# Routed expert rows: gate and factor applied per row, added straight into the output, and the routing reordered

## The edit

The residual x1 is written to the output tensor itself, and gb is spread over a tensor gb_dram with a row for each token. For each block, beside the factors, the rows of gb are gathered; VectorE multiplies the block's output rows by both in one operation (before: ScalarE, by the factor alone), and the scatter adds them to the output. The zeroed sum, its read back and the last stage are gone. GpSimd's program is written out for all 39 blocks, without the gate operations. In the routing, ScalarE makes four of every eight isrow matrices (a square of the difference, then relu of one minus it), and VectorE's low parts of the first weights stand behind part of the factor work. Table loads of ScalarE are drawn forward by two one-element operations, and the zeroing of psO stands earlier.

```diff
@@ attention @@
+            act.wait_ge(setup, 3)
+            nc.scalar.activation(warm[:], eps[:], ACT.Exp)
             for w in ALL:
                 body(w)
...
                 if 1 <= w.b <= B:
-                    sp.dma_start(sum_dram.rearrange("(b g p) d -> b p g d", b=B, p=P)[w.b - 1], zero[:].rearrange(
-                        "p (a d) -> p a d", a=1).to_broadcast([P, TPB, D])).then_inc(zero_st, 16)
+                    sp.dma_start(gb_dram[(w.b - 1) * S:w.b * S, :], m6[0, w.b - 1, GB:GB + 1, :].to_broadcast([S, D])).then_inc(gb_st, 16)
...
+                if w.proj == TPB:
+                    dve.wait_ge(a_v, TPB + 1)
+                    for n in range(2):
+                        ins = nc.vector.memset(psO[n][:], 0.0)
+                    ins.then_inc(o_zero, 1)
                 if w.norm is not None:
                     low_qk(w.norm)
...
-            dve.wait_ge(a_v, TPB + 1)
-            for n in range(2):
-                ins = nc.vector.memset(psO[n][:], 0.0)
-            ins.then_inc(o_zero, 1)
@@ experts, sync @@
-            sp.dma_start(X1[:], rows(x1_dram)).then_inc(s_x1, 16)
             blocks(sp, body)
-            out_v = rows(out.rearrange("b s d -> (b s) d"))
-            for v in range(2):
-                sp.wait_ge(s_ys[v], 16 * RC * ((BLOCKS + 1 - v) // 2))
-            for g in range(ENDS):
-                sp.dma_start(ya[:, g * END:(g + 1) * END, :], rows(sum_dram)[:, g * END:(g + 1) * END, :]).then_inc(f_sum[g], 16)
-            for g in range(ENDS):
-                sp.wait_ge(f_x, g + 1)
-                sp.dma_start(out_v[:, g * END:(g + 1) * END, :], X1[:, g * END:(g + 1) * END, :]).then_inc(s_out, 16)
-            sp.wait_ge(s_out, 16 * ENDS)
@@ experts, scalar @@
+            act.wait_ge(l_place, 1)
+            for c in range(LISTS):
+                if c >= 2:
+                    act.wait_ge(l_sum, c - 1)
+                for k in range(ROWS_ACT):
+                    n, t = (c * LIST + k) // NT, (c * LIST + k) % NT
+                    ins = nc.scalar.activation(away[:, c % 2, k, :], K.upto16[:], ACT.Square, bias=nplace[:, n, t:t + 1])
+                ins.then_inc(l_away, 1)
+                act.wait_ge(l_away, c + 1)
+                nc.scalar.activation(isrow[:, c % 2, 0:ROWS_ACT, :], away[:, c % 2, :, :], ACT.Relu, bias=cnt[:, 65:66], scale=-1.0).then_inc(l_row_act, 1)
             for n in range(W2):
                 high(0, 0, n)
-            high_x(0, 0)
             act.wait_ge(r_dif, 1)
             nc.scalar.activation(dif[:], dif[:], ACT.Exp).then_inc(r_exp, 1)
+            nc.scalar.activation(warm[:], cnt[:, 0:1], ACT.Silu)
+            high_x(0, 0)
...
-                    if p == 0 and reused(i, 2):
-                        out_rows(u, i - 2)
@@ experts, gpsimd: the gate operations go from gather, factors and scatter @@
-                pool.wait_ge(gate_in, i + 1)
-                nc.gpsimd.tensor_tensor(gate[:, u:u + 1], cnt[:, 0:1], cnt[:, 0:1], ALU.add).then_inc(gate_in, 1)
...
                 for r in range(RC):
                     nc.gpsimd.indirect_dma_start(mrow[:, v, r:r + 1], None, mult_dram,
-                                                 bass.IndirectOffsetOnAxis(ap=of[:, v, r:r + 1], axis=0)).then_inc(s_mr[v], 16)
+                                                 bass.IndirectOffsetOnAxis(ap=of[:, v, 1, r:r + 1], axis=0)).then_inc(s_mr[v], 16)
+                    nc.gpsimd.indirect_dma_start(gr[:, v, r, :], None, gb_dram,
+                                                 bass.IndirectOffsetOnAxis(ap=of[:, v, 0, r:r + 1], axis=0)).then_inc(s_gr[v], 16)
...
-                    nc.gpsimd.indirect_dma_start(sum_dram, bass.IndirectOffsetOnAxis(ap=go[:, v, r:r + 1], axis=0),
+                    nc.gpsimd.indirect_dma_start(y_rows, bass.IndirectOffsetOnAxis(ap=go[:, v, r:r + 1], axis=0),
                                                  yr[:, v, r, :], None, bounds_check=B * S - 1, oob_is_err=False,
                                                  compute_op=ALU.add).then_inc(s_ys[v], 16)
...
-            def body(u, i, more):
...
-            blocks(pool, body)
+            for i in range(BLOCKS):
+                u = i % 2
+                if i == 1:
+                    pool.wait_ge(s_mult, 16)
+                if i >= 1:
+                    factors(1 - u, i - 1)
+                if i >= 2:
+                    scatter(u, i - 2)
+                if i + 2 < BLOCKS:
+                    gather(u, i + 2)
@@ experts, vector @@
-                    nc.vector.tensor_scalar(isrow[:, c % 2, k, :], K.upto16[:], placeb[:, n, t:t + 1], None, ALU.is_equal)
+                    if k >= ROWS_ACT:
+                        nc.vector.tensor_scalar(isrow[:, c % 2, k, :], K.upto16[:], placeb[:, n, t:t + 1], None, ALU.is_equal)
...
-            for n in range(W2):
-                low(0, 0, n)
-            low_x(0, 0)
-            nc.vector.tensor_copy(come[:, 0, :], lists[:, 0, 2 * RC:3 * RC]).then_inc(l_come, 1)
-
             for n in range(2):
-                src = (LG, lg2)[n]
+                ins = nc.vector.tensor_tensor(dif[:, n, :, :], (LG, lg2)[n][:], over(val[:, n, :]), ALU.subtract)
+            ins.then_inc(r_dif, 1)
...
+            kept(0)
             link(nc.vector.scalar_tensor_tensor(out=come_f, in0=no, scalar=float(B * S), in1=come_f, op0=ALU.mult, op1=ALU.add))
             link(nc.vector.tensor_copy(lists[:, 2, 0:TILES_B], come_f))
+            for n in range(W2):
+                low(0, 0, n)
+            low_x(0, 0)
+            nc.vector.tensor_copy(come[:, 0, :], lists[:, 0, 2 * RC:3 * RC]).then_inc(l_come, 1)
+            kept(1)
...
+            def rows_scaled(v, b):
+                dve.wait_ge(m_y_ps, b + 3)
+                dve.wait_ge(s_mr[v], 16 * RC * (b // 2) + 16 * RC)
+                dve.wait_ge(s_gr[v], 16 * RC * (b // 2) + 16 * RC)
+                if reused(b, 2):
+                    dve.wait_ge(s_ys[v], 16 * RC * (b // 2))
+                for r in range(RC):
+                    ins = nc.vector.scalar_tensor_tensor(out=yr[:, v, r, :], in0=psY[v][:, r, :], scalar=mrow[:, v, r:r + 1],
+                                                         in1=gr[:, v, r, :], op0=ALU.mult, op1=ALU.mult)
+                ins.then_inc(m_y, 1)
...
+                    if p == 0 and reused(i, 2):
+                        rows_scaled(u, i - 2)
                     if p == 0 and reused(i, 1):
                         of_list(1 - u, i - 1)
...
             of_list((BLOCKS - 1) % 2, BLOCKS - 1)
+            rows_scaled((BLOCKS - 2) % 2, BLOCKS - 2)
             go_list((BLOCKS - 1) % 2, BLOCKS - 1)
-
-            dve.wait_ge(s_x1, 16)
-            dve.wait_ge(s_gb, 16)
-            for g in range(ENDS):
...
-                nc.vector.tensor_tensor(y, y, gb, ALU.mult).then_inc(f_gate, 1)
-                dve.wait_ge(f_gate, g + 1)
-                nc.vector.tensor_tensor(x, x, y, ALU.add).then_inc(f_x, 1)
+            rows_scaled((BLOCKS - 1) % 2, BLOCKS - 1)
```

More of the change, by code:

```diff
@@ L49 @@
 LISTS = 2 * NT // LIST
+ROWS_ACT = 4
 GC = 16
@@ L52 @@
 ROUND = 1.5 * 2.0 ** 23
-END = 4
-ENDS = NT // END
 WS = 64.0
@@ L81, in adaln @@
     h2_dram = nc.dram_tensor("h2_dram", (B * S, D), F32, kind="Internal").ap()
-    x1_dram = nc.dram_tensor("x1_dram", (B * S, D), F32, kind="Internal").ap()
-    sum_dram = nc.dram_tensor("sum_dram", (B * S, D), F32, kind="Internal").ap()
+    y_rows = out.rearrange("b s d -> (b s) d")
+    gb_dram = nc.dram_tensor("gb_dram", (B * S, D), F32, kind="Internal").ap()
     mult_dram = nc.dram_tensor("mult_dram", (2 * B * S, 1), F32, kind="Internal").ap()
@@ L89, in adaln, with attention @@
         K = Constants(nc, whole)
-        attention(nc, x, qkv_wT, qkv_b, out_wT, out_b, cT, wmod, gate_w, ident, ident16, rope, below, counts, mod_dram, x1_dram, h2_dram, sum_dram, LG, K)
-        experts(nc, w1, w2, w3, mod_dram, x1_dram, h2_dram, sum_dram, mult_dram, LG, K, out)
-def attention(nc, x, qkv_wT, qkv_b, out_wT, out_b, cT, wmod, gate_w, ident, ident16, rope, below, counts, mod_dram, x1_dram, h2_dram, sum_dram, LG, K):
+        attention(nc, x, qkv_wT, qkv_b, out_wT, out_b, cT, wmod, gate_w, ident, ident16, rope, below, counts, mod_dram, y_rows, h2_dram, gb_dram, LG, K)
+        experts(nc, w1, w2, w3, h2_dram, gb_dram, mult_dram, LG, K, y_rows)
+def attention(nc, x, qkv_wT, qkv_b, out_wT, out_b, cT, wmod, gate_w, ident, ident16, rope, below, counts, mod_dram, y_rows, h2_dram, gb_dram, LG, K):
     with ExitStack() as ctx:
@@ L115, in attention @@
         xC = sb("xC", [P, 2, D])
+        warm = sb("warm_exp", [P, 1])
         eps = sb("eps", [P, 1])
@@ L166, in attention @@
         ob = sb("ob", [P, D])
-        zero = sb("zero", [P, D])
         psS = [ctx.enter_context(nc.psum_tensor(f"psS{i}", [P, 2, HALF], F32)) for i in range(2)]
@@ L181, in attention @@
         setup = sem("setup")
-        zero_set = sem("zero_set")
         o_zero = sem("o_zero")
@@ L237, in attention @@
         h2_st = [sem(f"h2_st{u}") for u in range(2)]
```

(105 more changed lines are left out.)

## The program it belongs to

```python
mod = (_silu(L0_c) @ L0_wmod).reshape(L0_c.shape[0], 6, 1, -1)
sa, ca, ga, sb, cb, gb = (mod[:, 0], mod[:, 1], mod[:, 2], mod[:, 3], mod[:, 4], mod[:, 5])
...
h = _layernorm(x, axis=-1) * (1 + ca) + sa
x = x + ga * _L0_attn_ref(h, ...)
h = _layernorm(x, axis=-1) * (1 + cb) + sb
x = x + gb * _L0_ffn_ref(h, ...)
...
# inside _L0_ffn_ref
logits = x @ gate_w
mult, sel = _sparse_mixer_routing(logits)      # factors and numbers of the two experts of a token
w = jnp.sum(mult[:, :, None] * (sel[:, :, None] == jnp.arange(E)[None, None, :]), axis=1)
h = jax.nn.silu(jnp.einsum('th,ehf->etf', x, w1)) * jnp.einsum('th,ehf->etf', x, w3)
out = jnp.einsum('etf,efh,te->th', h, w2, w)
```

## Where the time went without the edit

| what | value |
|---|---|
| median of three runs | 1475.59 us |
| profiled execution | 1474.35 us, its span 1472.4 us |
| mean granted TensorE clock | 0.950 |
| busy: PE, DVE, ACT, POOL | 1313.4, 979.1, 981.4, 816.9 us |
| block stretch, 860 to 1430 us: one gather of factors (L1347) | 0.958 us on POOL, the next 0.30 us behind |
| the second indirect gather of rows (L1336, at 786.89 us) | 0.96 us on POOL |
| the same stretch: scaling of 128 output rows (L1297) | 0.472 us on ACT |
| GpSimd, from one block's first operation to the next's (852.42 to 868.58 us) | 16.16 us |

### One profiled run, no edit

One profiled execution on the slowest core, in us unless ns is written; L12 is line 12 of the kernel. 1 busy time (PEld: TensorE's weight loads), 2 busy tenths in 40 slices (PEclk: granted clock), 3 DMA queues, 4 the chain that ended last, 5 costly groups with the idle time before them and its releaser, 6 DMA issues. The chain is left out here.

```text
span 1472.4 us, 32436 instructions
## 1 busy us (share of the span) xinstructions
PE 1313.4 (89%) x12357; PEld 879.0 (60%) x12357; DVE 979.1 (67%) x1861; ACT 981.4 (67%) x1150; POOL 816.9 (55%) x744
## 2 busy tenths in 40 slices
PE   6569999999999999999724899999999999999990
PEld 3333344444444443333413788888888888888880
DVE  5865676666666664222486787787778777777865
ACT  2568787777777777999312567666766767676650
POOL 4646667677676774111202566665666666566631
PEclk9979999999999999999856999999999999999995
DMA  3003100001000000000163566766776777677716
GB/s 120 19 15 105 66 23 30 23 27 30 27 30 23 26 23 20 25 23 26 58 236 137 195 207 225 247 213 207 243 239 209 222 238 228 202 239 243 214 32 228
DMA packets 118613, 181.98 MB, mean 124 GB/s; under 512 B 11812, under 2 KB 94628, under 8 KB 118520
## 3 DMA queue, kind: packets, MB, share of 16 engines
q1 hardware_dynamic: 101016, 161.99, 31.9%
q0 software_dynamic: 17504, 18.71, 6.3%
HBM read 155.44 MB, written 27.05 MB: 124 GB/s over the span
## 5 line engine op out<-in xcount | busy, mean ns | idle before, releaser
L455 ACT ACTIVATE EX<-psS 128x1024 f32<-128x1024 f32 x512 | 501.8, 1025 | 116.6 <-PE psS L921 113.1
L1610 PE MATMUL psG<-xh,wh 128*128 128x256 f16 x1248 | 342.4, 274 | 6.7 <-DVE wl L1463 5.3
L1610 PE MATMUL psG<-xh,wl 128*128 128x256 f16 x1248 | 342.4, 274 | 0.0
L1610 PE MATMUL psG<-xl,wh 128*128 128x256 f16 x1248 | 342.3, 274 | 0.0
L949 PE MATMUL psO<-EX,V 128*17 128x256 f32 x4096 | 272.1, 384 | 0.0
L1463 DVE SCALAR_TENSOR_TENSOR wl<-wf,wh 128x2048 f16<-128x2048 f32 x117 | 266.7, 2280 | 0.0
L1284 ACT ACTIVATE wh<-wf 128x2048 f16<-128x2048 f32 x117 | 224.1, 1915 | 33.8 <-DMA wf<-w 33.8
L921 PE MATMUL psS<-QT,KT 64*128 64x512 f16 x1024 | 194.8, 389 | 13.1 <-ACT EX L455 6.0
L1310 ACT ACTIVATE sg<-psG 128x512 f32<-128x512 f32 x156 | 93.1, 597 | 163.8 <-PE psG L1610 163.8
L1594 PE MATMUL psY<-wh,hh 128*128 128x256 f16 x624 | 170.9, 274 | 2.3 <-ACT yr L1297 2.3
L1594 PE MATMUL psY<-wl,hh 128*128 128x256 f16 x624 | 170.9, 274 | 0.0
(11 more groups left out here) (231 smaller groups left out, 1879.9 us busy)
## 6 DMA issues: line engine op xcount, KB each, us to landing
wf<-w SPq DMA_DIRECT2D x117, 1024.0 KB, 7.1
xA<-x SPq DMA_DIRECT2D x32, 128.0 KB, 2.0
sum_dram<-zero SPq DMA_DIRECT2D x4, 1024.0 KB, 4.8
X<-x_dram SPq DMA_DIRECT2D x1, 4096.0 KB, 15.5
wf<-sum_dram SPq DMA_DIRECT2D x8, 512.0 KB, 7.3
y<-X SPq DMA_DIRECT2D x8, 512.0 KB, 5.5
xC<-x SPq DMA_DIRECT2D x28, 128.0 KB, 2.2
x_dram<-x SPq DMA_DIRECT2D x28, 128.0 KB, 1.7
```

The lines of the kernel that those rows point to most:

```text
L455: nc.scalar.activation(EX[:, n % EXN, :], psS[n % 2][:].rearrange("p h q -> p (h q)"), ACT.Exp, scale=SCALE).then_inc(b_exp, 1)
L1610: mm = nc.tensor.matmul(psG[p % 2][:, g, n, :], (wh, wl)[a][:, u, n, k * F + f * P:k * F + (f + 1) * P], (xh, xl)[b][:, u, k, :], start=(k ...
```

## Forecast, written ahead of the run

Three serial stretches and the long block stretch decide, with TensorE the bound in the blocks (429.57 of 430 us busy); gains of 24 + 4 + 5 + 4 + 1 = 38 us take 1475.6 to 1437.6 us, range 1429 to 1446.

## On the chip

The edit cost 3.2% of the run time.

The changed kernel takes 1524.68 us (median of 4 runs, 1518.63 to 1526.20), the kernel before 1475.99 us in the same comparison: a ratio of 1.0323 (95% interval 1.0294 to 1.0352). The forecast was 1437.6 us. The profiled execution took 1524.29 us, its span is 1522.5 us.

What follows compares the result with a forecast made beforehand.

Steps and rivals of the forecast that it cites:

- The blocks: In the blocks: VectorE gains two operations, GpSimd two gathers for three gates; both stay below TensorE, so nothing is added.
- a rival at 3%: In the blocks: VectorE's extra rows or extra gathers delay TensorE by 1.2 us in each of 35, 1480 us; chance 3%.
- The end: After the last scatter: 26.6 us of stages removed, about 2.5 us come back through extra gathers, 24 us gained.
- Routing, first gather and Silu table: Before the blocks: ScalarE taking 32 of 64 isrows 5 us, gate gone and splits behind 4, Silu load ahead 1.
- Start of attention: At first scores: psO zeroed earlier, about 3 us, and exponent's table load made ahead, 1.3 us; 4 us gained.

## Looking back

### Why the prediction was wrong

- **The blocks: the step that failed, and the main cause.** The forecast said that GpSimd takes on two gathers for three gate operations, stays less busy than TensorE, and that "nothing is added". From the first Silu to the last scatter 78.5 us were added, 76.3 of them in 18 late blocks. GpSimd works through its program in order, and the gather of the rows for TensorE stood last in each block, behind the two gathers of gate rows that the change put in. What counts is when that gather lands, not how busy GpSimd is. Before the change one was issued at 861.53 us, landed 4.4 us later at 865.9, and TensorE took the rows at 872.15: 6.2 us in hand. After it, one was issued at 1315.95 and landed 6.5 us later, 2.2 us after TensorE wanted the rows. That is 8.4 us later, from rows of the two traces: 5.5 from the queue's first operation to the last gather (14.6 us against 9.1), 0.8 because the queue starts later in the block, behind VectorE's row scaling, and 2.1 from a slower landing (the DMA engines were at 0.99 from 1316.0 to 1322.5 us, against 0.43 from 861.5 to 866.0; that the load slowed it was not tried by itself). Of the 5.5 us, the two extra gathers are 2.5. Three of GpSimd's DMA instructions that overlapped VectorE's splits of the weights took 1.1, 1.8 and 1.5 us more than they would have, 4.4 in all, and the gate operations that went gave back about 1.5.
- **The shown cause.** With the gather put first and nothing else changed, the kernel took 1449.1 us instead of 1524.7, and TensorE was busy 200.00 us of 200. With the old order and the gate rows' gathers left out behind the second block it took 1450.2 us. With the changed kernel's order and gathers kept and the gate operations put back it took 1520.3. The forecast named a rival at 3%: VectorE's extra row scaling or the extra gathers delay TensorE by 1.2 us in each of 35 blocks, 1480 us. VectorE's scaling is in both fast kernels. The delay by the gathers was the right mechanism; its chance and its size were not: 18 late blocks lost 2.4 to 7.4 us each, 76.3 in all, and not 35 blocks 1.2.
- **A wait can cost more than its length.** The 18 late gathers stopped TensorE for 51.7 us together, 2.2 to 4.8 us each, and the late blocks lost 76.3 us. With 12 of the waits TensorE fell to half clock (granted 0.50, 1.2 GHz), 11 times for 3.4 us and once for 6.8; those blocks lost 4.1 us or more each. With the other six, of 2.2 to 3.0 us, the granted clock stayed at 1.00, and the loss was little more than the wait. What decides which it is stays open. The Trainium skill, page "TensorE: Matmul & The Clock Gate", section "What's actually happening", has two clock levels that follow how busy the array has been of late; the trace agrees on the two levels, with matmuls starting 0.21 us apart after such a wait and 0.11 before it.
- **The end: 24 us forecast.** The stretch behind the last scatter shrank from 29.3 to 10.3 us, by 19.0, and the gathers ahead of it gave back 2.1 (644.2 against 642.1 us of blocks with the gather first). So 16.9: the extra gathers were sized about right (2.5 us), but the forecast took the end to come with the last landing, and 7.6 us pass behind it in which no engine works. Moving the last wait from GpSimd to SyncE made this stretch 1.4 us shorter, 8.9 us in place of 10.3, and the kernel no faster within its spread (1454.0 us, 1447.4 to 1455.8).
- **Routing, first gather and Silu table: 10 us forecast, 10.9 measured,** 63.3 to 52.4 us. The lists of small matrices took 19.7 us instead of 24.8 (5.1 less, forecast 5), and the first gather started 0.2 us after its list and lasted 1.19 us.
- **Start of attention: 4 us forecast, 1.4 lost.** The forecast gave 3 us to the zeroing of psO made earlier and 1.3 to the exponent's table load made ahead. The first scores came 2.3 us earlier (87.76 for 90.08). The load brought only 0.3 us: it now stands ahead of the first exponent in ScalarE's program, but behind the last copies into KT and QT, and starts at 88.01, after the scores. The first exponents, before and after, begin 1.99 and 1.65 us behind the first scores:

```profile
92.07 3.77 ACT L455 ACTIVATE EX<-psS 128x1024 f32<-128x1024 f32 x4
...
89.41 2.83 ACT L451 ACTIVATE EX<-psS 128x1024 f32<-128x1024 f32 x3
```

  The change also writes four megabytes of gate rows from DRAM to DRAM in the first bodies, each megabyte 17.2 us under way where the zeroing of the sum took 4.8. The forecast left that out. TensorE stops there for 2.75 us and falls to half clock, and in the profiled executions of four more kernels with the same attention program the loss was 2.1 to 7.4 us. Written in 32 thin pieces over all of attention, with the gather put first, the stall is gone, attention ends 2.5 us earlier than before the change, and the kernel falls from 1449.1 to 1443.3 us.
- **What is left.** That last kernel, with the gather first and the gate rows in thin pieces, does all the work of the change and is 2.1% faster than before. It is 5.7 us above the 1437.6 forecast. In its profiled execution the end with the longer blocks brought 6.7 us less than forecast and the start of attention 1.5 less, and the stretch from the routing to the first Silu 2.1 more (12.1 for 10).

### What to carry to other kernels

For an engine whose program is a queue, add up the time to the item that a bound engine needs, and compare the landing with the moment of need: 6.2 us in hand were the budget here, and a share of busy time (270 of 430 us) hid it. Put what feeds the bound engine first in the queue, what only has to be done some time behind it. Price waits of TensorE with the half-clock stretches that can follow them: here 51.7 us of waits cost 76.3 us, and one of 2.2 us cost 4.1 while another cost 2.4.

### What the runs showed of the hardware that was not expected

- Late gathers fell on nearly every second block: after a late one (18.6 to 23.6 us) the next was on time (16.17 us), as VectorE waited for TensorE and did not hold up GpSimd's scatters and row gathers.
- Waits of nearly the same length had unlike costs: after 2.24 us the granted clock fell to 0.50 for 3.4 us, after 2.54 us it stayed at 1.00.
- Indirect DMA instructions on GpSimd took 2.08, 3.37 and 2.54 us in place of 0.95, 1.58 and 1.0 when they overlapped a VectorE operation with two SBUF inputs.
- A one-megabyte DRAM-to-DRAM broadcast of a 1 KB row took 17.2 us to land at 66 to 76 GB/s, against 4.8 us for the same size written from SBUF; in pieces of 128 KB one took 3.9 us.
- The kernels here that end with an indirect scatter have 4 to 8 us between its landing and their end with no instruction in the trace. From the last scatter's start to the end it was 10.3 to 10.4 us in four of them, 8.9 with the last wait on SyncE, and 6.7 in the kernel with fewer gathers; some 2.7 of these are the landing. What fills them is open.
